# A two-layer interaction network: H's transfers issued by ScalarE on its own queue, and all four engine orders laid anew

**Trace summary.** The page is one execution under the profiler, slowest core; times in us unless marked ns, Lnnn a source line. Parts: engine busy times, 40 slices in busy tenths (PEclk is TensorE's granted clock), DMA queues, the critical chain, the costliest instruction groups (busy, mean ns, idle before and its releaser), DMA issues.

```text
span 135.8 us, 1360 instructions; the slowest of 8 cores (133.3 to 135.8 us)
## 1 busy us (share of the span) xinstructions
PE 118.0 (87%) x448; PEld 52.8 (39%) x448; DVE 106.2 (78%) x80; ACT 70.5 (52%) x104; POOL 97.9 (72%) x55
## 2 busy tenths in 40 slices
PE   6858979999920299999999999999999999999970
PEld 2214434457500147733333334546453533333310
DVE  0699779998097895039899999999939989999343
ACT  3642283598157994510385675960668229720142
POOL 0055699489949999505999799699999959992000
PEclk9999999999997557999999999999999999999998
DMA  3899998998981071000019800300000030000000
GB/s 109 191 285 300 338 313 264 300 262 226 346 280 52 2 196 38 0 0 2 0 14 296 311 1 0 77 0 0 0 0 5 0 77 0 0 0 0 0 7 2
DMA packets 8422, 14.59 MB, mean 107 GB/s; under 512 B 1376, under 2 KB 1760, under 8 KB 8416
## 3 DMA queue, kind: packets, MB, share of 16 engines
q1 hardware_dynamic: 8416, 14.52, 36.2%
HBM read 13.44 MB, written 0.03 MB: 99 GB/s over the span
## 4 chain that ended last, share of the span: by engine, by line
PE 63%; SPq 16%; DMA 14%; ACT 2%; issue 2%; DVE 2%; ACTq 0%
PE acc L782 42%; DMA R<-turned 14%; PE acc L741 12%; SPq L319 6%; PE acc L750 6%; SPq L327 3%; PE acc L732 3%; SPq L332 3%; SPq L311 1%; DVE x L565 1%; ACT Hp L467 1%; DVE sums L628 1%; SPq L357 1%; ACT hid L446 1%; PE acc L758 0%
## 5 line engine op out<-in xcount | busy, mean ns | idle before, releaser
L602 DVE TENSOR_TENSOR z<-Hp,R 128x2048 f32<-128x2048 f32 x24 | 54.1, 2285 | 11.4 <-PE acc L782 8.3
L663 POOL TENSOR_TENSOR x_lo<-x,x_hi 128x1024 fp32r<-128x1024 f32 x21 | 51.0, 2450 | 6.4 <-ACT x_hi L427 6.4
L782 PE MATMUL acc<-z,w_sb 128*64 128x512 f32 x192 | 44.5, 596 | 0.0
L679 POOL TENSOR_TENSOR zp<-Hd,R 128x1024 f32<-128x1024 f32 x16 | 37.6, 2381 | 8.0 <-PE acc L782 6.5
L427 ACT ACTIVATE x_hi<-x 128x1024 fp32r<-128x1024 f32 x21 | 22.2, 1059 | 22.2 <-DVE x L565 21.8
L565 DVE TENSOR_TENSOR x<-Vp,R 128x1024 f32<-128x1024 f32 x21 | 25.1, 1217 | 5.9 <-DMA R<-turned 4.9
L732 PE MATMUL acc<-z,w_whole 128*128 128x512 f32 x42 | 21.2, 645 | 9.1 <-ACT hid L446 7.9
L467 ACT ACTIVATE Hp<-Hd 32x512 f32<-32x512 f32 (+1 forms) x40 | 23.8, 595 | 6.5 <-DMA Hd<-hid 3.0
L782 PEld LDWEIGHTS acc<-z,w_sb 128*64 128x64 f32 x192 | 13.1, 137 | 25.8 <-issue 25.8
L741 PE MATMUL acc<-x_hi,w_hi 128*128 128x512 f32 x42 | 19.5, 464 | 0.9 <-POOL w_lo L522 0.7
L741 PE MATMUL acc<-x_hi,w_lo 128*128 128x512 f32 x42 | 17.1, 408 | 0.0
(11 more groups left out here) (32 smaller groups left out, 54.0 us busy)
## 6 DMA issues: line engine op xcount, KB each, us to landing
R<-turned SPq DMA_DIRECT2D x4, 1024.0 KB, 13.8
R<-turned SPq DMA_DIRECT2D x10, 256.0 KB, 7.9
zp<-w_pairs SPq DMA_DIRECT2D x7, 256.0 KB, 7.6
V<-v_rows SPq DMA_DIRECT2D x3, 512.0 KB, 9.4
R<-turned SPq DMA_DIRECT2D x3, 512.0 KB, 10.9
w_sb<-w SPq DMA_DIRECT2D x2, 512.0 KB, 17.5
Hd<-hid SPq DMA_DIRECT2D x8, 128.0 KB, 2.4
V<-v_first SPq DMA_DIRECT2D x1, 256.0 KB, 3.1
```

Source lines behind the costliest of these rows:

```text
L602: nc.vector.tensor_tensor(z[:, place % Z_RING, :].rearrange("p (n w) -> p n w", w=w), Hp[:, c - 1, 0:w].unsqueeze(1).to_broadcast([128, kg ...
L663: nc.gpsimd.tensor_tensor(x1_lo[:, s % PART_RING, :], x1[:, s % X_RING, :], x1_hi[:, s % PART_RING, :].bitcast(f32), ALU.subtract).then_in ...
L679: nc.gpsimd.tensor_tensor(zp[:, place % ZP_RING, :].rearrange("p (n w) -> p n w", w=w), Hd[:, t % H_SLOTS, 0:w].unsqueeze(1).to_broadcast( ...
L782: last = nc.tensor.matmul(acc2[half * O2:(half + 1) * O2, t % 2, 0:w], w2_sb[:, j * kg + n, :], group[:, n * w:(n + 1) * w], start=first a ...
```

**Old kernel.**

| What | Before |
|---|---|
| time, median of three | 137.72 us |
| the profiled execution: its time, its span | 137.62 us, 135.8 us |
| TensorE (PE) busy | 118.0 us (87%) |
| VectorE (DVE) busy | 106.2 us (78%) |
| GpSimd (POOL) busy | 97.9 us (72%) |
| ScalarE (ACT) busy | 70.5 us (52%) |
| share of the chain that ended last: PE | 63% |
| share of that chain: SyncE's issues (SPq) and DMA | 16% and 14% |

**Reference program.**

```python
def cin_layer(x0, hidden, W, b):            # x0 (b, e, 64), hidden (b, e, 64)
    Wr = W.reshape(W.shape[0], 64, 64)
    z = einsum('ofh,bef,beh->boe', Wr, x0, hidden) + b[:, None]
    return relu(z)

x0 = transpose(x, (0, 2, 1))
z1 = cin_layer(x0, x0, W1, b1)              # 128 outputs
direct1, nxt = z1[:, :64], z1[:, 64:]
z2 = cin_layer(x0, transpose(nxt, (0, 2, 1)), W2, b2)   # 64 outputs
return sum(concatenate([direct1, z2], axis=1), axis=-1) # (512, 128)
```

**Modification.** The function `repeat_hidden`, with the same waits and the same two transfers, moves from SyncE's program to ScalarE's, right behind the instruction that writes `hid`. SyncE no longer waits for H: it loads W2 whole before R of tile 2, R of tile 2 in three chunks in place of two, then V and R of tile 3. The orders of all four engines are new; in TensorE's, ten groups of layer 2 of tile 0 come before or among the first groups of tile 2.

```diff
-            [(0, 1), (1, 2), (2, 4), (4, 6), (6, 8)]] + [[(0, 4), (4, 8)]] * (TILES - 2)
+            [(0, 1), (1, 2), (2, 4), (4, 6), (6, 8)], [(0, 2), (2, 4), (4, 8)], [(0, 4), (4, 8)]]
...
 PE_ORDER = [
...
-    ("whole", 1, 1), ("whole", 1, 2), ("high", 1, 3), ("squares", 1, 0), ("low", 1, 3), ("high", 1, 4),
-    ("high", 1, 5), ("whole", 1, 7), ("high", 1, 6), ("low", 1, 4), ("low", 1, 5), ("low", 1, 6), ("whole", 2, 0),
-    ("high", 2, 1), ("high", 2, 3), ("high", 2, 2), ("low", 2, 1), ("low", 2, 3), ("squares", 2, 0), ("low", 2, 2),
-    ("high", 2, 6), ("high", 2, 7), ("turned", 0, 4), ("turned", 0, 5), ("direct", 0, 0), ("direct", 0, 1),
...
+    ("whole", 1, 1), ("high", 1, 3), ("squares", 1, 0), ("high", 1, 5), ("low", 1, 3), ("whole", 1, 7),
+    ("whole", 1, 2), ("high", 1, 4), ("turned", 0, 5), ("high", 1, 6), ("turned", 0, 4), ("turned", 0, 3),
+    ("low", 1, 5), ("turned", 0, 2), ("low", 1, 4), ("direct", 0, 1), ("low", 1, 6), ("direct", 0, 3),
+    ("direct", 0, 2), ("direct", 0, 0), ("squares", 2, 0), ("whole", 2, 0), ("turned", 0, 6), ("high", 2, 3),
+    ("high", 2, 7), ("high", 2, 6), ("low", 2, 3), ("high", 2, 1), ("high", 2, 5), ("turned", 0, 7), ("turned", 1, 5),
...
 POOL_ORDER = [
...
+    ("low", 2, 2), ("low", 3, 1), ("low", 3, 0), ("low", 3, 5), ("low", 3, 2), ("low", 3, 7), ("direct", 2, 3),
+    ("low", 3, 4), ("low", 3, 3), ("direct", 1, 0), ("low", 3, 6), ("direct", 1, 1), ("direct", 2, 2),
+    ("direct", 2, 1), ("direct", 2, 0), ("direct", 3, 0), ("direct", 3, 2), ("direct", 3, 1), ("direct", 3, 3),
...
         def _(sp):
...
-            def repeat_hidden(t):
...
             load_v(2)
             load_w2(slice(half, NC2 * NT))
-            load_r(2, 0)
             load_w2(slice(0, half))
-            load_r(2, 1)
-            for t in range(TILES):
-                repeat_hidden(t)
-                if t == 1:
-                    load_v(3)
-                    for chunk in range(len(R_CHUNKS[3])):
-                        load_r(3, chunk)
+            for t in range(2, TILES):
+                if t > 2:
+                    load_v(t)
+                for chunk in range(len(R_CHUNKS[t])):
+                    load_r(t, chunk)
...
         def _(act):
...
+            def repeat_hidden(t):
+                w = WIDTHS[t]
+                if t >= H_SLOTS:
+                    act.wait_ge(zp_made, last_direct(t - H_SLOTS) + 1)
+                    act.wait_ge(h_ready, last_turn(t - H_SLOTS) + 1)
+                act.wait_ge(hid_ready, t + 1)
+                for r in range(2):
+                    act.dma_start(Hd[r::2, t % H_SLOTS, 0:w], hid[64:128, 0:w]).then_inc(hd_loaded, 16)
...
                 if what == "take hidden":
                     take_hidden(t)
+                    repeat_hidden(t)
```

More of the change, by code:

```diff
@@ L66 @@
     ("first half", 0, 0), ("whole", 0, 0), ("whole", 0, 1), ("whole", 0, 2), ("whole", 0, 3), ("whole", 0, 4),
-    ("high", 0, 5), ("high", 0, 6), ("whole", 0, 7), ("low", 0, 5), ("squares", 0, 0), ("whole", 1, 0), ("low", 0, 6),
-    ("whole", 1, 1), ("whole", 1, 2), ("high", 1, 3), ("squares", 1, 0), ("low", 1, 3), ("high", 1, 4),
-    ("high", 1, 5), ("whole", 1, 7), ("high", 1, 6), ("low", 1, 4), ("low", 1, 5), ("low", 1, 6), ("whole", 2, 0),
-    ("high", 2, 1), ("high", 2, 3), ("high", 2, 2), ("low", 2, 1), ("low", 2, 3), ("squares", 2, 0), ("low", 2, 2),
@@ L81 @@
-    ("turned", 3, 7),
+    ("high", 0, 5), ("low", 0, 5), ("squares", 0, 0), ("high", 0, 6), ("whole", 0, 7), ("low", 0, 6), ("whole", 1, 0),
+    ("whole", 1, 1), ("high", 1, 3), ("squares", 1, 0), ("high", 1, 5), ("low", 1, 3), ("whole", 1, 7),
+    ("whole", 1, 2), ("high", 1, 4), ("turned", 0, 5), ("high", 1, 6), ("turned", 0, 4), ("turned", 0, 3),
+    ("low", 1, 5), ("turned", 0, 2), ("low", 1, 4), ("direct", 0, 1), ("low", 1, 6), ("direct", 0, 3),
+    ("direct", 0, 2), ("direct", 0, 0), ("squares", 2, 0), ("whole", 2, 0), ("turned", 0, 6), ("high", 2, 3),
@@ new lines @@
+    ("high", 2, 7), ("high", 2, 6), ("low", 2, 3), ("high", 2, 1), ("high", 2, 5), ("turned", 0, 7), ("turned", 1, 5),
+    ("direct", 1, 3), ("direct", 1, 2), ("high", 2, 4), ("high", 2, 2), ("low", 2, 7), ("low", 2, 6), ("low", 2, 1),
+    ("low", 2, 5), ("low", 2, 4), ("turned", 1, 4), ("turned", 1, 2), ("turned", 1, 7), ("low", 2, 2),
+    ("turned", 1, 6), ("squares", 3, 0), ("high", 3, 1), ("high", 3, 0), ("low", 3, 1), ("turned", 1, 3),
+    ("low", 3, 0), ("high", 3, 5), ("high", 3, 2), ("low", 3, 5), ("high", 3, 7), ("high", 3, 4), ("low", 3, 2),
@@ new lines @@
+    ("turned", 2, 4), ("low", 3, 7), ("turned", 2, 5), ("low", 3, 4), ("turned", 2, 2), ("high", 3, 3),
+    ("turned", 2, 7), ("high", 3, 6), ("low", 3, 3), ("low", 3, 6), ("direct", 2, 3), ("direct", 1, 0),
+    ("direct", 1, 1), ("turned", 2, 6), ("turned", 2, 3), ("direct", 2, 2), ("direct", 2, 1), ("direct", 2, 0),
+    ("turned", 3, 5), ("direct", 3, 0), ("turned", 3, 4), ("turned", 3, 3), ("direct", 3, 2), ("direct", 3, 1),
+    ("turned", 3, 6), ("direct", 3, 3), ("turned", 3, 7), ("turned", 3, 2),
@@ L82 @@
 ]
 DVE_ORDER = [
-    ("turn v", 0, 0), ("w1 sum", 0, 0), ("whole", 0, 0), ("first half", 0, 0), ("squares low", 0, 0),
+    ("turn v", 0, 0), ("w1 sum", 0, 0), ("first half", 0, 0), ("squares low", 0, 0), ("whole", 0, 0),
     ("w1 sum", 0, 2), ("whole", 0, 1), ("w1 sum", 0, 3), ("whole", 0, 2), ("whole", 0, 3), ("w1 sum", 0, 5),
     ("whole", 0, 4), ("split", 0, 5), ("split", 0, 6), ("whole", 0, 7), ("squares weights", 0, 0), ("whole", 1, 0),
-    ("whole", 1, 1), ("split", 1, 3), ("whole", 1, 2), ("split", 1, 4), ("split", 1, 5), ("squares low", 1, 0),
@@ L91 @@
[L91 to L99, removed]
+    ("whole", 1, 1), ("squares low", 1, 0), ("split", 1, 3), ("split", 1, 5), ("split", 1, 4), ("whole", 1, 7),
@@ new lines @@
+    ("whole", 1, 2), ("split", 1, 6), ("squares low", 2, 0), ("turned", 0, 5), ("turned", 0, 4), ("turned", 0, 3),
+    ("turned", 0, 2), ("split", 2, 3), ("split", 2, 7), ("whole", 2, 0), ("split", 2, 6), ("turned", 0, 6),
+    ("turned", 0, 7), ("split", 2, 1), ("split", 2, 5), ("turned", 1, 5), ("turned", 1, 4), ("split", 2, 4),
+    ("squares low", 3, 0), ("split", 2, 2), ("turned", 1, 2), ("turned", 1, 7), ("split", 3, 1), ("split", 3, 0),
+    ("join", 0, 0), ("split", 3, 5), ("sums", 0, 0), ("turned", 1, 6), ("split", 3, 2), ("split", 3, 7),
@@ L100 @@
+    ("turned", 1, 3), ("split", 3, 4), ("split", 3, 3), ("split", 3, 6), ("turned", 2, 4), ("turned", 2, 5),
+    ("turned", 2, 2), ("turned", 2, 7), ("turned", 2, 6), ("turned", 2, 3), ("join", 1, 0), ("turned", 3, 5),
+    ("sums", 1, 0), ("turned", 3, 4), ("turned", 3, 3), ("join", 2, 0), ("turned", 3, 6), ("sums", 2, 0),
+    ("turned", 3, 7), ("turned", 3, 2), ("join", 3, 0), ("join", 3, 1), ("sums", 3, 0), ("sums", 3, 1),
 ]
 ACT_ORDER = [
-    ("copy v", 0, 0), ("copy v first", 0, 0), ("w1 high", 0, 0), ("square", 0, 0), ("w1 high", 0, 1),
+    ("copy v first", 0, 0), ("square", 0, 0), ("copy v", 0, 0), ("w1 high", 0, 1), ("w1 high", 0, 0),
@@ L106 @@
     ("w1 high", 0, 2), ("w1 high", 0, 3), ("w1 high", 0, 4), ("w1 high", 0, 5), ("w1 high", 0, 6), ("high", 0, 5),
[L107 to L115, removed]
@@ L116 @@
-    ("take z2", 2, 0), ("relu z2", 2, 0), ("take z2", 3, 0), ("take z2", 3, 1), ("relu z2", 3, 0), ("relu z2", 3, 1),
+    ("w1 high", 0, 7), ("high", 0, 6), ("squares weights high", 0, 0), ("copy v", 1, 0), ("w1 high", 0, 8),
+    ("square", 1, 0), ("take hidden", 0, 0), ("high", 1, 3), ("high", 1, 5), ("take direct", 0, 0), ("high", 1, 4),
+    ("square", 2, 0), ("turn", 0, 2), ("high", 1, 6), ("turn", 0, 1), ("turn", 0, 3), ("copy v", 2, 0),
+    ("high", 2, 3), ("high", 2, 7), ("take direct", 1, 0), ("high", 2, 6), ("take hidden", 1, 0), ("square", 3, 0),
@@ new lines @@
+    ("turn", 1, 2), ("high", 2, 1), ("high", 2, 5), ("turn", 1, 1), ("turn", 1, 3), ("take z2", 0, 0), ("high", 2, 4),
+    ("copy v", 3, 0), ("high", 2, 2), ("high", 3, 1), ("high", 3, 0), ("relu z2", 0, 0), ("high", 3, 5),
+    ("take direct", 2, 0), ("high", 3, 2), ("take hidden", 2, 0), ("high", 3, 7), ("high", 3, 4), ("turn", 2, 2),
+    ("high", 3, 3), ("turn", 2, 1), ("turn", 2, 3), ("high", 3, 6), ("take hidden", 3, 0), ("take z2", 1, 0),
+    ("turn", 3, 2), ("relu z2", 1, 0), ("turn", 3, 1), ("turn", 3, 3), ("take z2", 2, 0), ("take direct", 3, 0),
@@ L117 @@
+    ("relu z2", 2, 0), ("take z2", 3, 0), ("take z2", 3, 1), ("relu z2", 3, 0), ("relu z2", 3, 1),
 ]
 POOL_ORDER = [
[L121 to L128, removed]
+    ("w1 sum", 0, 1), ("w1 low", 0, 1), ("w1 low", 0, 0), ("w1 low", 0, 2), ("w1 low", 0, 3), ("w1 sum", 0, 4),
@@ new lines @@
+    ("w1 low", 0, 4), ("w1 low", 0, 5), ("w1 sum", 0, 6), ("w1 low", 0, 6), ("w1 sum", 0, 7), ("low", 0, 5),
+    ("w1 low", 0, 7), ("w1 sum", 0, 8), ("low", 0, 6), ("w1 low", 0, 8), ("low", 1, 3), ("direct", 0, 1),
+    ("direct", 0, 3), ("direct", 0, 2), ("low", 1, 5), ("low", 1, 4), ("low", 1, 6), ("direct", 0, 0), ("low", 2, 3),
```

(2 more changed lines are left out.)

**After the run.** Change in run time: +1.9%.

The changed kernel is slower. Its median is 142.56 us over five runs (139.91 to 149.54) against 137.81 us (136.72 to 138.95) before; its two fastest runs, 139.91 and 140.82 us, against those of before give a ratio of 1.019, with a 95% interval of 1.012 to 1.027. In a later comparison of the two kernels the ratio was 1.025 (1.014 to 1.036).

What follows compares the result with a forecast made beforehand. The prediction took TensorE to be held up near 40 us by H's transfer behind R loads: 8.7 us idle plus 2.9 us of clock, together 11.6, about two thirds kept, 7.7 off 137.7, giving 130.0 us, between 126.5 and 134.0.

Steps and rivals of the forecast that it cites:

- The idle TensorE near 40 us: TensorE, busy 2.32 of 11 us between 36 and 47 us, gets layer 2 of tile 0 while R of tile 2 lands.
- the 8.7 forecast: TensorE's idle time between 36 and 47 us, 11.0 - 2.32 = 8.7 us, taken as all on the path.
- the 2.9: Cost of TensorE's lowered clock (0.74 from 47 to 58 us), put at 0.26 x 11 = 2.9 us.
- Why it was idle: Near 40 us: H of the first tile queued on SyncE behind tile 2's R loads, one transfer taking 12.6 us.
- H of tile 0 should land a few us after hid is written: With its own queue, H of tile 0 lands well before R of tile 2, and ScalarE no longer waits for it.
- The sum: 8.7 us of idle TensorE plus 2.9 us of clock, together 11.6; about two thirds kept, 7.7 us off 137.7.
- The strongest way to a slower kernel: ScalarE stands until GpSimd's last direct product of tile 1, delaying H of tile 3: about 140 us; slower given 0.06.
- The likeliest 130.0 us: Whole kernel: expected time after 7.7 us off 137.7, between 126.5 and 134.0; faster by over 1% given 0.87.

**Why the prediction was wrong.**

The main cause of the slowdown is one VectorE instruction: the subtraction that makes the low part of the squares of tile 3. It needs 0.68 us. The new orders put it into a stretch in which GpSimd's instructions follow each other without a gap, and there it was held off: it took 7.7 to 7.9 us on six of eight cores in one execution and 7.9 us on five of eight in another, while GpSimd and TensorE, which VectorE feeds, ran dry. In the second execution the cores that escaped finished in 130.2 to 130.6 us, the held ones in 137.1 to 138.1 us. With only its first operand taken from PSUM in place of SBUF (which leaves the true low part of those squares out, and changes no order, wait or size) the kernel took 133.6 and 135.0 us, where the change took 139.9 and 140.8; with the subtraction moved to GpSimd it took 134.5 and 137.8 us, and on another chip 134.9 and 135.5, against 139.9 to 143.8 for the change and 137.3 for the kernel before. One run of this last kind took 141.3 us through a single core of 139.5 us, which is not explained. The Trainium skill (SBUF — State Buffer, section "SBUF: two separate sides") says that VectorE and GpSimd share a pair of SBUF ports under an exclusive lock, which a VectorE instruction with two SBUF inputs needs against a GpSimd one that reads SBUF; these runs agree, beside GpSimd instructions that read SBUF: up to 7.90 us with both operands in SBUF and 0.68 us with one.

Point by point:

- **The idle TensorE near 40 us would be filled, and its clock kept: right.** Between 36 and 47 us TensorE's busy time on the slowest core rose from 2.32 to 9.48 us, and from 47 to 58 us the granted clock rose from 0.74 to 1.00. That is 7.2 us of the 8.7 forecast, and the 2.9.
- **Why it was idle: half right.** The prediction blamed the transfer of H (the half of layer 1 that layer 2 multiplies) behind the loads, and also had the new orders fill the gap. With the transfers and loads moved and the old orders kept, the kernel took 138.9 us and TensorE still waited 8.0 us in one piece. So the queue by itself gave nothing; the gain needs layer 2 of tile 0 ahead of tile 2. The chain of waits before said as much: it led back through ScalarE's list to the load of R, which ended at 42.40 us, and not to H's transfer.
- **"H of tile 0 should land a few us after hid is written", hid being H's source: too hopeful.** While loads ran, H of tile 0 took 7.2 us to land on the slowest core of the change and up to 8.6 us on others, against 2.4 us in the median and 12.6 us at most before. The queue was its own, but the transfer engines were not: from 30 to 36 us, while H was under way, their mean busy share was full (1.02 in the profile). ScalarE, which was to wait for it no longer, still waited 2.8 us in all before it could turn H. And TensorE was left waiting: on the slowest core of the kernel with the operand from PSUM, where H took up to 9.3 us, TensorE waited 3.7 us for a turned product (H, copied by ScalarE with its partitions turned, times R), and VectorE 4.5 us for the turn of H:

```profile
PE acc L779 <- DVE z L599: 3.7, 1, 3.7
```

```profile
DVE z L599 <- ACT Hp L462: 4.5, 1, 4.5
```

- **The sum took everything outside the hole as unchanged: this step failed.** It counted 8.7 us of idle time and 2.9 us of clock near 40 us, kept 7.7 of the 11.6, and put what the new orders do elsewhere at nothing. Two costs were missing. The first is the hold. From 70 to 82 us TensorE lost 12.00 - 6.54 = 5.5 us on the slowest core, and the clock was low behind the idle time: the fourteen matmuls that follow took 2.05 + 4.03 us there, and 1.03 (half of the 2.06 of eight) + 2.33 us on a core that was not held, so 2.7 us more. The second is the start. The new order has the low part of group 5 and the squares of tile 0 ahead of two groups of layer 1, and TensorE waited for both (us in total, times, longest):

```profile
PE acc L746 <- POOL x_lo L659: 1.5, 1, 1.5
PE acc L754 <- DVE w_sq_parts L609: 0.9, 1, 0.9
```

  Its busy time from 17 to 23 us fell from 5.05 to 3.00 us, and from 23 to 30 us the clock was 0.61 on this core (0.87 on one other, full on six). The start was read from the two traces and not tried by itself. Together 5.5 + 2.7 + 2.05 and 7.00 x 0.39 = 2.7 make 13.0 us lost against 7.2 + 2.9 = 10.1 won; that is 2.9 us of the 5.0 by which the slowest spans differ (140.8 and 135.8 us), and the rest is not assigned. The middle of the eight cores shows it more plainly: in the profiled executions the median span was 134.4 us before, 130.3 us with the operand from PSUM, and 137.5 us with the change. The change won 4.1 us and the hold cost 7.2.
- **The strongest way to a slower kernel: wrong cause, and 140 us only by luck near the measured time.** It had ScalarE stand behind GpSimd's direct products (H times R) of tile 1 before H of tile 3 could go. On the slowest core ScalarE wrote hid of tile 3 from 114.20 to 114.88 us and issued its transfers at 114.99, so it did not wait there. The 6.16 us that ScalarE did stand, at the copy of x for tile 3 to PSUM (V), came from VectorE's hold.
- **The likeliest 130.0 us: not reached even without the hold.** With the hold gone the kernel gains about 2 to 4 us over the one before, not 7.7. What the traces show in the way is the late H of tile 0 and the start, neither tried by itself; and the slowest of eight cores sets the time (133.2 us where the best had 128.9).

The profile before held the clue. The subtraction of tile 3 took 1.9 us there on every core and that of tile 2 took 2.9 us on five, where others of the same size took 0.68 to 0.78: they were already being held.

**What to carry to other kernels.**

When an order is laid anew, look for VectorE instructions with both operands in SBUF whose row is longer than others of their size, and see what GpSimd does beside them; keep them out of stretches that GpSimd fills, give them a PSUM operand, or move them to GpSimd. Here the last two freed the instruction: 0.68 us from PSUM, and 1.28 to 1.38 us on GpSimd. A busy engine in the profile may be standing: compare an instruction's longest time with its shortest before trusting its busy share. If cores of one execution fall into two groups of spans, the row whose length falls into the same two groups is the cause to test first.

**What the runs showed of the hardware.**

A held VectorE instruction need not be let in when the GpSimd instruction beside it ends. On some cores it was, and took 0.91 to 1.06 us; on the others it stood through three more GpSimd instructions, 7.2 us beyond its 0.68, and ended just after GpSimd had run dry, which happened because VectorE itself feeds it. What decides between the two is not known. The time that it stands is counted as busy (VectorE's 111.1 us on the slowest core). When it does get in, the next GpSimd instruction is some 0.45 us longer (2.86 against 2.40 us). A transfer of H on a queue of its own still took 7.2 to 8.6 us while loads ran, against 2.4 us in the median.
